# A hybrid of convolutions, attention and spectral filters on eight cores: where and in what form its filters are split into two parts

### What is the reference?

```python
def _stu_conv(phi, u, n):
    # phi: (L, K) time-domain filters; u: (b, sl, d); K = 16, d = 128, sl = 784
    Vf = fft.rfft(phi, n=n, axis=0)
    Uf_p = fft.rfft(u, n=n, axis=1)
    Uf_m = fft.rfft(u * sgn3, n=n, axis=1)              # sgn: +1, -1, +1, ...
    U_plus = fft.irfft(Vf[None, :, :, None] * Uf_p[:, :, None, :], n=n, axis=1)[:, :sl]
    U_minus = fft.irfft(Vf[None, :, :, None] * Uf_m[:, :, None, :], n=n, axis=1)[:, :sl]
    return (U_plus, U_minus * sgn[None, :, None, None])

# for each branch i with frac in (1, 2, 4, 8), on x[:, :T // frac]:
out = einsum('btkd,k,kde->bte', U_plus, sigma ** 0.25, Mpp[i])
out = out + einsum('btkd,k,kde->bte', U_minus, sigma ** 0.25, Mpm[i])
# plus an autoregressive sum over three shifts with M_u; the branches are summed with weights
```

### Which lines change?

The host hands over the filters in compact form, one row of 520 values for each of 32 (16 filters, even and odd times), in place of the shifted tiles. In the convolution block GpSimd splits the 32 rows into a high and a low part, SyncE stores both in DRAM, and 128 transfers from DRAM to DRAM write the shifted form, both parts, for all partitions. The token block loads both parts of a group, by two transfers, into one of three buffers from which TensorE reads directly; a buffer is free when its convolutions are done. The splits on GpSimd and VectorE in the token block are gone, and the filters are loaded ahead from one image into the next. The mixes' staging area moves within its buffer, with one more wait on its stores.

```diff
+        phis = sh.tok[0:2 * NK, :, :, :].rearrange("n a t c -> n (a t c)")
+        phi_raw, phi_hi, phi_lo = (phis[:, PHI_W * i:PHI_W * (i + 1)] for i in range(3))
...
+            sp.dma_start(phi_raw, ai["phi"]).then_inc(s_phi_in, 16)
...
+            for part, phi in enumerate((phi_hi, phi_lo)):
+                sp.wait_ge(s_phi, part + 1)
+                sp.dma_start(phid[:, part], phi).then_inc(s_phi_out, 16)
+            sp.wait_ge(s_phi_out, 32)
+            for p in range(128):
+                sp.dma_start(toepd[p], phid[:, :, 127 - p:127 - p + HALF + 1]).then_inc(s_toep, 16)
+            sp.wait_ge(s_toep, 16 * 128)
...
+            pool.wait_ge(s_phi_in, 16)
+            pool.tensor_copy(phi_hi.bitcast(F32R), phi_raw).then_inc(s_phi, 1)
+            pool.wait_ge(s_phi, 1)
+            pool.tensor_tensor(phi_lo.bitcast(F32R), phi_raw, phi_hi, ALU.subtract).then_inc(s_phi, 1)
...
-                dve.wait_ge(s_tail, 3)
+                dve.wait_ge(s_tail, 3); dve.wait_ge(s_phi_out, 32)
...
-FILTS = 2
-SPLITS = 2
+SPLITS = 3
...
-        WORK = FILTS * 2 * TW + MIXES * 512 + 4 * HALF + T
+        WORK = MIXES * 512 + 4 * HALF + T
...
-        toep_hi = sb("toep_hi", [128, SPLITS, 2, TW], F32R); toep_lo = sb("toep_lo", [128, SPLITS, 2, TW], F32R)
+        assert 4096 <= WORK
+
+        toep = sb("toep", [128, SPLITS, 2, 2, TW], F32R)
...
-        split = Ev("filters_split", 2 * NK); split_hi = Ev("filters_high", 2 * NK)
-        filt_in = [Ev(f"filter_in{i}", 16 * 2 * NK // FILTS) for i in range(FILTS)]
+        filt_in = [sem(f"filter_in{i}") for i in range(SPLITS)]
...
+            def filters(g):
+
+                d, j = divmod(g, 2 * NK)
+                half, n = divmod(2 * j, 2 * NK)
+                cols = HALVES[half][0][1] + 1
+                if g >= SPLITS: sp.wait_ge(pC.s, 2 * (g - SPLITS) + 2)
+                for f in range(2):
+                    sp.dma_start(toep[:, g % SPLITS, :, f, 0:cols].bitcast(F32), toepd[:, n + f, :, 0:cols]).then_inc(filt_in[g % SPLITS], 16)
             def load_mix(d):
-
-                def filters(j):
-                    half, n = divmod(2 * j, 2 * NK)
-                    cols = HALVES[half][0][1] + 1
-
-                    W(sp, split, j - FILTS + 1, d)
-                    sp.dma_start(toep[:, j % FILTS, :, 0:cols], ai["toep"][:, n:n + 2, 0:cols]).then_inc(filt_in[j % FILTS].s, 16)
-                filters(0)
                 for m in range(4 * NK):
                     half, n = divmod(m, 2 * NK)
                     m0, m1 = HALVES[half][1][0], HALVES[half][1][-1] + 1
-                    if m % 2 == 0 and m + 2 < 4 * NK: filters(m // 2 + 1)
+                    ahead = 2 * NK * d + m // 2 + SPLITS - 1
+                    if m % 2 == 0 and ahead < 2 * NK * NI: filters(ahead)
 
                     W(sp, pZ, m - MIXES + 1, d)
                     sp.dma_start(mixr[:, m % MIXES, m0:m1, :], mixd[n, :, m0:m1, :]).then_inc(mix_in[m % MIXES].s, 16)
                     if m == MIXES - 1 and d != 0: store(d - 1)
             mix_branches()
+            for g in range(SPLITS - 1): filters(g)
...
-            def split_filters(d, js):
-                for j in js:
-                    half, n = divmod(2 * j, 2 * NK)
-                    cols = HALVES[half][0][1] + 1
-                    hi, lo = toep_hi[:, j % SPLITS, :, 0:cols], toep_lo[:, j % SPLITS, :, 0:cols]
-                    W(pool, filt_in[j % FILTS], 16 * (j // FILTS + 1), d)
-
-                    W(pool, pC, 2 * (j - SPLITS) + 2, d)
-                    pool.tensor_copy(hi, toep[:, j % FILTS, :, 0:cols]).then_inc(split_hi.s, 1)
-
-                    if d == NI - 1: continue
-                    W(pool, split_hi, j + 1, d)
-                    pool.tensor_tensor(lo, toep[:, j % FILTS, :, 0:cols], hi, ALU.subtract).then_inc(split.s, 1)
-            def last():
-
-                done = POOL_SPLIT
-                split_filters(0, range(0, done[0]))
-                for k in range(3):
-                    root(lnv, lns, k + 1, NI - 1)
-                    split_filters(0, range(done[k], done[k + 1]))
-                split_filters(NI - 1, range(2 * NK))
             root(lnv0, lns0, 1, 0)
-            for k in range(3): root(lnv, lns, k + 1, 0)
-            last()
+            for d in range(NI):
+                for k in range(3): root(lnv, lns, k + 1, d)
...
-                    if src == 0: W(pe, split, j + 1, d)
+                    g = 2 * NK * d + j
+                    if src == 0: pe.wait_ge(filt_in[g % SPLITS], 32 * (g // SPLITS + 1))
...
-                        for u_part, t_part in ((U_hi, toep_lo), (U_lo, toep_hi), (U_hi, toep_hi)):
-                            ins = pe.matmul(out[:, :, c0 - t0:t1 - t0], u_part[:, src, i, :], lagged(t_part, j % SPLITS, src, c0 - 128 * i, t1 - 128 * i),
-                                            start=(i == 0 and t_part is toep_lo), stop=(i == tiles_in[-1] and u_part is U_hi and t_part is toep_hi), skip_group_check=True)
+                        for u_part, low in ((U_hi, 1), (U_lo, 0), (U_hi, 0)):
+                            ins = pe.matmul(out[:, :, c0 - t0:t1 - t0], u_part[:, src, i, :], lagged(low, g % SPLITS, src, c0 - 128 * i, t1 - 128 * i),
+                                            start=(i == 0 and low == 1), stop=(i == tiles_in[-1] and u_part is U_hi and low == 0), skip_group_check=True)
...
+                    if a and not last_one:
+                        for i in range(2): dve.wait_ge(both_out[i], 32 * MIX_GROUPS // 2)
...
-            def low_filters(d, js):
-                for j in js:
-                    cols = HALVES[j // NK][0][1] + 1
-                    W(dve, split_hi, j + 1, d)
-                    dve.tensor_tensor(toep_lo[:, j % SPLITS, :, 0:cols], toep[:, j % FILTS, :, 0:cols], toep_hi[:, j % SPLITS, :, 0:cols], ALU.subtract).then_inc(split.s, 1)
...
-                low_filters(NI - 1, range(NK + 1))
                 add_spectral(NI - 1, 0)
-                low_filters(NI - 1, range(NK + 1, 2 * NK))
...
+    phid = nc.dram_tensor("filter_scratch", (2 * NK, 2, PHI_W), F32, kind="Internal").ap()
+    toepd = nc.dram_tensor("shifted_scratch", (128, 2 * NK, 2, HALF + 1), F32, kind="Internal").ap()
...
-    toep = phi.transpose(1, 0, 2).reshape(32, 128 + HALF)[:, 127 - _np.arange(128)[:, None] + _np.arange(HALF + 1)[None, :]].transpose(1, 0, 2)
+    phi = phi.transpose(1, 0, 2).reshape(32, 128 + HALF)
+    first = phi[:, 127 - _np.arange(8)[:, None] + _np.arange(9)[None, :]].transpose(1, 0, 2)
     tail = _np.zeros((2, 128, 32, 9), _np.float32)
-    tail[0, 0:8] = tail[0, 64:72] = tail[1, 8:16] = toep[0:8, :, 0:9]
+    tail[0, 0:8] = tail[0, 64:72] = tail[1, 8:16] = first
```

More of the change, by code:

```diff
@@ L92 @@
 AT_W = dict(tanh=20, sums=4, shift=8, border=12, max=24, scale=32, quant=36, bn_std=38, bn=54, logits=12, coef=58, constants=70, mixu=80)
-NK = 16
+NK = 16; PHI_W = 128 + HALF
 POOL_FIRST = 7; POOL_ALL = 11
@@ L119, in __init__, with conv_layers @@
         self.tok = sb("tok", [128, 2, NT, 128]); self.nrm = sb("nrm", [128, 2, NT, 129])
-def conv_layers(nc, ai, sh, mixd):
+def conv_layers(nc, ai, sh, phid, toepd):
     with ExitStack() as ctx:
@@ L171, in conv_layers @@
         s_tail_in = sem("tail_filters_in"); s_tail = sem("tail_filters_made")
+        s_phi_in = sem("filters_in"); s_phi = sem("filters_split"); s_phi_out = sem("split_filters_stored"); s_toep = sem("filters_shifted")
         block = ctx.enter_context(nc.Block())
@@ L828, with token_layers @@
               ar=[AT_U + 4 + EARLY, CONV_AT[2 * NK - 1] + 3], out=[CONV_AT[2 * NK - 1] + 2.5, CONV_AT[4 * NK - 1] + 4])
-POOL_SPLIT = [sum(CONV_AT[2 * j] <= NS + ln["turn"] for j in range(2 * NK)) for ln in LAST_CHAIN[0]] + [2 * NK]
 AT_NEXT = dict(x=[50.1, 50.2], tok=[50, 51], ln=dict(stats=52, aggr=54, norm=56), t=[60.1, 60.2], tev=[60, 61], w=[64.1, 64.2], wev=[64, 65])
 AT_MIX = [6 + 7.75 * g for g in range(MIX_GROUPS)]; MIX_APART = 3
-def token_layers(nc, ai, sh, out_dram, NI, mixd):
+def token_layers(nc, ai, sh, out_dram, NI, mixd, toepd):
     with ExitStack() as ctx:
@@ L867, in token_layers @@
         carve = carver(work, WORK)
-        toep = carve([FILTS, 2, TW]); mixr = carve([MIXES, 4, 128]); UT = carve([2, 2, 2, QUART]); res = carve([T])
-        raw2 = work[:, 0:2048].rearrange("p (s h w) -> p s h w", s=2, h=2); both2 = work[:, 3072:5120].rearrange("p (s h w) -> p s h w", s=2, h=2)
+        mixr = carve([MIXES, 4, 128]); UT = carve([2, 2, 2, QUART]); res = carve([T])
+        raw2 = work[:, 0:2048].rearrange("p (s h w) -> p s h w", s=2, h=2); both2 = work[:, 2048:4096].rearrange("p (s h w) -> p s h w", s=2, h=2)
         kept = side[:, 2600:2600 + 1024].rearrange("p (a i c) -> p a i c", a=2, i=4)
-        assert 5120 <= WORK - T
-        toep_hi = sb("toep_hi", [128, SPLITS, 2, TW], F32R); toep_lo = sb("toep_lo", [128, SPLITS, 2, TW], F32R)
+        assert 4096 <= WORK
+        toep = sb("toep", [128, SPLITS, 2, 2, TW], F32R)
```

(12 more changed lines are left out.)

### Where does the old version spend its time?

The page is one execution under the profiler, slowest core; times in us unless marked ns, Lnnn a source line. Parts: engine busy times, 40 slices in busy tenths (PEclk is TensorE's granted clock), DMA queues, the critical chain, the costliest instruction groups (busy, mean ns, idle before and its releaser), DMA issues. The chain is left out here.

```text
span 1672.9 us, 37270 instructions; the slowest of 8 cores (1666.6 to 1672.9 us)
## 1 busy us (share of the span) xinstructions
PE 1506.6 (90%) x16116; PEld 953.6 (57%) x16116; DVE 1397.4 (84%) x2634; ACT 1377.9 (82%) x1095; POOL 161.7 (10%) x146
## 2 busy tenths in 40 slices
PE   5999999999999999996878888679779989996998
PEld 2575775564557757782223333234456557886888
DVE  7999999999899999978999899899989798553211
ACT  6999999999899999957999999899999886221222
POOL 3020000000000000000000000000014642321111
PEclk9999999999999999998999999898999999998999
DMA  4000000000000000001122221100001112341445
GB/s 124 2 2 2 2 2 2 2 1 2 2 2 2 2 2 2 2 1 31 52 70 59 71 77 39 36 1 1 2 24 53 52 39 58 101 110 45 119 124 148
DMA packets 71603, 61.22 MB, mean 37 GB/s; under 512 B 6664, under 2 KB 66192, under 8 KB 71440
## 3 DMA queue, kind: packets, MB, share of 16 engines
q1 hardware_dynamic: 71440, 58.83, 12.9%
HBM read 49.62 MB, written 9.19 MB: 35 GB/s over the span
## 5 line engine op out<-in xcount | busy, mean ns | idle before, releaser
L335 PE MATMUL c_acc<-c_ring,c_onehot 128*32 128x378 f32 (+3 forms) x8928 | 708.0, 478 | 16.1 <-DVE c_ring L619 8.8
L398 ACT ACTIVATE c_ring<-c_xn,c_w_neg 128x1458 f32<-128x1458 f32 (+2 forms) x466 | 686.1, 1563 | 26.2 <-PE c_acc L335 24.2
L627 DVE TENSOR_SCALAR c_ring<-c_xn,c_w 128x1458 f32<-128x1458 f32 (+2 forms) x650 | 597.4, 992 | 21.3 <-PE c_acc L335 20.5
L335 PEld LDWEIGHTS c_acc<-c_ring,c_onehot 128*32 128x32 f32 x8928 | 456.0, 110 | 267.4 <-issue 73.3
L1448 ACT ACTIVATE t_ring<-t_ring 128x2736 f32<-128x2736 f32 (+39 forms) x270 | 494.7, 1879 | 29.6 <-DVE t_ring L1794 26.4
L1794 DVE TENSOR_SCALAR t_ring<-proj 128x484 f32<-128x484 f32 (+55 forms) x1127 | 447.9, 470 | 20.1 <-PE t_psS L1323 16.6
L1323 PE MATMUL t_psS<-t_ring,vhot 128*32 128x144 f32 (+39 forms) x4608 | 319.8, 411 | 84.4 <-ACT t_ring L1448 50.2
L1323 PEld LDWEIGHTS t_psS<-t_ring,vhot 128*32 128x32 f32 x4608 | 121.3, 113 | 293.4 <-issue 153.0
L1430 ACT ACTIVATE t_filter_work<-t_psC,sg 128x392 f32<-128x392 f32 x128 | 74.8, 585 | 160.8 <-PE t_psC L1278 101.1
L1278 PE MATMUL t_psC<-t_toep_lo,t_U_hi 128*128 128x392 f32 (+1 forms) x320 | 115.2, 360 | 8.7 <-ACT t_filter_work L1430 4.6
L1290 PE MATMUL t_psZ<-t_filter_work 128*128 128x98 f32 (+2 forms) x512 | 108.9, 355 | 9.6 <-ACT t_filter_work L1430 9.4
(11 more groups left out here) (360 smaller groups left out, 838.0 us busy)
## 6 DMA issues: line engine op xcount, KB each, us to landing
t_filter_work<-in_toep_dram SPq DMA_DIRECT2D x32, 393.0 KB, 3.5
t_filter_work<-mix_scratch SPq DMA_DIRECT2D x64, 192.0 KB, 2.8
mix_scratch<-t_filter_work SPq DMA_DIRECT2D x32, 256.0 KB, 2.3
t_filter_work<-in_toep_dram SPq DMA_DIRECT2D x32, 197.0 KB, 3.4
t_filter_work<-in_mp_dram SPq DMA_DIRECT2D x16, 256.0 KB, 3.7
t_filter_work<-in_mm_dram SPq DMA_DIRECT2D x16, 256.0 KB, 4.1
t_filter_work<-mix_scratch SPq DMA_DIRECT2D x64, 64.0 KB, 2.0
c_xin<-in_x_dram SPq DMA_DIRECT2D x1, 784.0 KB, 7.6
```

What stands on the lines that cost most here:

```text
L335: mm = pe.matmul(plane(acc[32 * g:32 * g + 32, ch, 0:HALF])[:, top - ROWS * h:end - ROWS * h, x0:x1], onehot[:, 31 - r:63 - r], ring[:, s ...
L398: act.activation(packed(ring[:, s % RING, g, :], where), window(xn, tap, where), ACT.Relu, bias=w0_neg[:, tap, 4 * r + g:4 * r + g + 1]).t ...
L627: dve.tensor_scalar(packed(ring[:, s % RING, g, :], inside(tap)), window(xn, tap, inside(tap)), w0[:, tap, 4 * r + g:4 * r + g + 1], 0.0, ...
```

### How fast was the old version?

| | |
|---|---|
| time, median of 3 runs (lowest, highest) | 1692.69 us (1675.58, 1735.31) |
| profiled execution, its own time | 1674.59 us |
| its span on the slowest core | 1672.9 us (all cores 1666.6 to 1672.9) |
| granted TensorE clock, all cores | 0.971 to 0.981 |
| PE busy | 1506.6 us (90%) |
| VectorE busy | 1397.4 us (84%) |
| ScalarE busy | 1377.9 us (82%) |
| GpSimd busy | 161.7 us (10%) |
| moved by DMA | 61.22 MB, mean 37 GB/s |
| GpSimd's cast to the high part (L1033) | 64 times, 1201 ns each |
| VectorE's low parts (L1761) | 32 times, 774 ns each |

### Did it help?

New time over old: 1.0064, so slower.

In 21 runs the changed kernel took 1690.68 us in the median (1686.58 to 1759.63); the kernel before, in 21 runs, 1693.52 us (1675.02 to 1767.36). Both medians hold executions in which some cores were granted a lower clock; without the slowest of these the ratio is 1.0064, with a 95% interval of 1.0034 to 1.0094: about 11 us slower. The lowest times, 1686.58 against 1675.02 us, are 12 us apart. The profiled execution took 1690.53 us, against 1674.59, its slowest core 1688.8 us.

A forecast was written before the change was run, and what follows sets the result against it. TensorE was taken as fullest under the attention and busy throughout the last stage; 9 us gained less 5 us lost gave about 4 us off the profiled 1674.6 us, near 1671, put at 1678 us for upward scatter, range 1660 to 1700.

The forecast's parts named there:

- The shifting costs nothing that the end sees: First convolution: 128 transfers in DRAM, about 13 MB, lie under it, as it moves hardly any data; cost nothing.
- Near 9 us gained, from waits of TensorE: Spectral convolutions: without the splits, 3.7 us, perhaps half of 7.9 us, and about 1.5 us are saved.
- 1.5 us where the halves of the last stage meet: Second image's convolution, alone at the end: removing the splits gains about 1.5 us between its two halves.
- less crowding on VectorE: First image's convolution under the attention: perhaps half of TensorE's 7.9 us wait on ScalarE's evacuations goes.
- The transfers then set the pace in the last half: Last half: doubled filter bytes stretch each group from 3.39 to 3.43 to 3.85 us; 1 to 7 us lost, 5 taken.

### Why was the prediction wrong?

It forecast 1678 us, a gain of about 4 us within a range of 1660 to 1700, from 9 us gained less 5 us lost. The kernel came out slower, by 0.64% (0.34 to 0.94%), about 11 us. The 1690.68 us lie inside the range, but the sign was wrong: both terms of the sum were too small in the measured kernel, and a third, larger cost was put at nothing.

**The main cause.** The change's gain of 21 us in the middle is real, but it is outweighed by 18 us lost in the first convolution and 13 us in the last stage. The 128 transfers from DRAM to DRAM that shift the filters, all in flight at once, filled the 16 DMA engines from 40 to 140 us, TensorE's instructions, which come over the same engines, arrived late, and the token block, the layers behind the convolutions, began at 788.3 us in place of 770.2. With one of them in flight at a time it began at 770.7 us in the median of the four cores whose granted clock was 0.970 to 0.984. With that, the mixes issued ahead of the filters, and the first image's result stored first, the kernel took 1649.97 us against 1675.66 us before the change on the same chip, 1.54% less, with the same split and the same bytes. So it was how the transfers were issued that made the change slower, not what it computes or moves.

**"The shifting costs nothing that the end sees."** This step failed, and it was the largest. It looked for data that somebody waits for, found none in the first convolution, and held the DMA engines to be free. But instructions travel over them too. A packet of instructions took 2.3 us on average where it took 1.1, and TensorE stood up to 5.1 us at "issue", the same time in which ScalarE and VectorE waited for it. On the slowest core the granted clock fell to 0.78 from 80 to 100 us. On all eight cores every issue wait of the matmuls above 0.3 us from 40 to 145 us, 34 in all, ended 1.0 to 4.6 us after a packet of instructions had landed; on the slowest core they sum to 16.5 us. In the same time before the change, and with one transfer in flight at a time, there were none on any core. The waits are longer than the 1.2 us by which a packet was slower; how long a packet stood in its queue before it started is not in the trace, so that this part stays inferred. The Trainium skill, "DMA: Bandwidth & Descriptors", section "Queues, rings and completion order", says that each DMA engine takes turns between the queues it has work for, packet by packet. The trace fits: the instruction packets still came while the other queue was full, slowed and not shut out.

**"Near 9 us gained, from waits of TensorE."** The prediction counted 3.7 us for a wait on the split, half of a 7.9 us wait for ScalarE's evacuations, and 1.5 us where the halves of the last stage meet. The direction was right, the sum too small. The stretch of the overlapped convolutions fell from 163.6 to 149.2 us. The wait on the split is gone. The wait for evacuations fell to 0.7 to 1.6 us, most of it and not half. The 1.5 us did not come: TensorE was busy in 18.50 of the 20 us from 1600 to 1620 us, before as after (core 2). The larger part of the gain came over VectorE: a sum of 128x488 took 1018 ns next to GpSimd's splits and 468 ns without, and ScalarE's tanh waited 17.3 us for such sums, then 1.9 us. With GpSimd's work put back as idle work, for which nobody waits, the stretch went back to 158.5 us, 9 of the 14, and the wait for evacuations to 7.4 to 8.1 us; so that wait, too, hung on GpSimd working beside VectorE. The prediction did name "less crowding on VectorE", at 4 us. The sign was in the page: ScalarE waited 26.4 us for VectorE's sums. The Trainium skill, "SBUF — State Buffer", section "Who interferes with whom", says that a tensor_scalar in a two-port mode and a GpSimd instruction block each other fully, on the pair of ports they share; the doubled duration agrees. That these sums ran in such a mode is not read from a row here.

**"The transfers then set the pace in the last half."** The size was near (5 us forecast, 7.9 measured: 58.9 to 66.8 us), which is luck, as the mechanism was wrong. The prediction scaled the DMA share by bytes and by packets, to 0.96 and 1.08, and took 0.95 for a ceiling; the share itself stood at 1.09 to 1.13 in the first convolution. When the mixes were issued ahead of the filters, with every byte still loaded, the share was 0.88 at 231 GB/s (core 2), TensorE was busy throughout, and the half took 59.0 us, as before the change. The cause is order: a mix load stood behind a filter load which waits for a buffer, and behind twice the bytes. With only the high parts loaded, half the filter bytes in the same order, it took 61.1 us. So the late issue alone costs 2.2 us and the bytes alone 0.1; the rest needs both.

**What the prediction did not see.** The store of the first image's result sits in the same queue, behind a filter load that waits for the second image's first convolutions. ScalarE waits for that store, and TensorE for ScalarE, 8.0 us where it was 4.6; the first half of the last stage took 92.5 us in place of 87.2. Stored first, it takes 82.6 us. The kernel before had 4.6 us of this wait as well; the prediction held TensorE to be busy throughout both halves, from two stretches of 20 us that hold neither this wait nor the one where the halves meet.

### What carries over to other kernels?

A free stretch of the DMA engines is not free for a burst of any density: keep few transfers in flight when bulk data is prepared beside compute, and look at "issue" waits and instruction packets, not only at data waits. When a load changes what it waits for, go through everything behind it in its queue, as each of those inherits that wait; put what is needed first in front. And GpSimd work that nobody waits for still has a price, to be read from VectorE's instructions next to it, by shape.

### What did the runs show of the hardware?

- With the DMA engines full for 100 us, the token block began at 780 to 795 us in one execution and at 788 to 801 in another, in place of 770. In a third, cores began at 771.5 us with 0.7 us of issue waits of the matmuls and at 797.3 us with 18.7 us of them. With a share of 0.16 they began at 770 to 772 us, but for two cores at a lower clock.
- TensorE's instructions come in packets of 16 KiB, one for about 252 matmuls and weight loads (32232 in 128 packets). They share the 16 DMA engines with data, and one took 1.1 us beside idle engines and 2.3 us beside full ones (core 6).
- A VectorE tensor_scalar of 128x336 took 378 ns without GpSimd's work and 800 to 832 ns beside GpSimd's copies and subtractions.
- The DMA share does not follow from bytes or packets. From 1620 to 1660 us of the kernel before it was 0.55 to 0.76, different on each core, for 166 to 177 GB/s. On core 2, 581 KB a group at 176 GB/s gave 0.72, and 778 KB a group, with half as many packets again, gave 0.88 at 231 GB/s.
- From 1540 to 1560 us on core 6 TensorE waited 7.7 us for the late store's chain, and the granted clock was 0.74. The 128x392 matmuls behind the wait took 0.53 us in place of 0.34, so the gap cost more than its length:

```profile
1540.00:1560.00 20.00, 12.30 (x56) 10.63 (x55) 0.00 (x0) 4.04 (x8) 0.00 (x0) 0.74 0.36 112
```
